# A patch-embedding product regrouped: eleven groups of 64 patches, one of 48 and one of 32

## The edit

Thirteen groups stay, with other sizes: groups 0 to 10 have 64 patches, group 11 has 48 (turns 88 to 93) and group 12 has 32 (turns 94 to 97). Group 10 does 16 pairs in each of turns 95 and 96 and none in turn 97, so that none are left behind the turns. Group 11 accumulates in bank 0 and group 12 in bank 1 (both used by `conv1` before), so neither waits for a `take`; group 11 waits for `low2` of 94 turns, where it waited for 96. The group 11 matmuls keep their shape, 64 columns of weights, of which 48 are used; those of group 12 have 32 columns where the last group had 16.

```diff
-NHG = -(-TOK // HG)
+NHG = 13
 GO = HG // NBAT
+OCT0 = [min(GO * G, OCTS - 4) for G in range(NHG)] + [OCTS]
+NTOK = [(OCT0[G + 1] - OCT0[G]) * NBAT for G in range(NHG)]
+LAST0 = OCT0[NHG - 1] * NBAT
...
+        def group(u):
+
+            return divmod(u, GO) if u < OCT0[NHG - 1] else (NHG - 1, u - OCT0[NHG - 1])
...
-            def product(G, s, pairs):
+            def product(G, s, pairs, bank=accp):
 
                 if pairs[0] == 0:
                     if isinstance(G, int) and G == 0:
                         pe.wait_ge(s_resc, NHG)
-                    pe.wait_ge(p_l2, G * GO + GO)
-                    need(pe, p_take, G * 4)
+                    pe.wait_ge(p_l2, OCT0[G + 1] if isinstance(G, int) else G * GO + GO)
+                    if bank is accp:
+                        need(pe, p_take, G * 4)
+                    else:
+                        pe.wait_ge(p_g1, 2 * OCTS)
...
             def last_product():
 
-                nt = TOK - (NHG - 1) * HG
+                nt = NTOK[NHG - 1]
                 pe.wait_ge(p_l2, OCTS)
-                pe.wait_ge(p_take, (NHG - 1) * 4)
                 for q0 in range(0, HALF, 4):
                     for j in range(4):
-                        pe.matmul(accp[32 * j:32 * j + nt, 0:2 * E], g2_h[0][:, q0 + j, 0:nt], wc[:, q0 + j, :, :],
+                        pe.matmul(PS[1][32 * j:32 * j + nt, 0:2 * E], g2_h[0][:, q0 + j, 0:nt], wc[:, q0 + j, :, :],
                                   start=(q0 == 0), stop=(q0 == HALF - 4), skip_group_check=True)
...
                 pairs = list(range(GO * c, GO * c + GO))
+                if u >= 95:
+                    pairs = list(range(32, 48) if u == 95 else range(48, 64) if u == 96 else ())
...
-                if ahead >= 0:
+                if not pairs:
+                    pass
+                elif ahead >= 0:
                     product(i * 2 + ahead, ahead % 2, pairs[:-1])
                     if 10 <= u < OCTS - 1:
                         images(n + 1)
                     product(i * 2 + ahead, ahead % 2, pairs[-1:])
...
             slots(pe, pe_step)
-            product(NHG - 3, 0, list(range(HALF // 2 - GO, HALF // 2)))
-            product(NHG - 2, 1, list(range(HALF // 2)))
+            product(NHG - 2, 1, list(range(HALF // 2)), PS[0])
             last_product()
...
                 if u >= 2:
-                    high2(n - 2, u % 2, (u - 2) // GO % 2, NBAT * ((u - 2) % GO), i * 2 + (u - 2) // GO)
+                    G, at = group(u - 2)
+                    high2(n - 2, u % 2, G % 2, NBAT * at, i * 2 + G)
...
             take(NHG - 3, NG - 2, 0)
-            take(NHG - 2, NG - 2, 1)
+            take(NHG - 2, NG - 2, 1, PS[0], NTOK[NHG - 2])
             last_take()
```

More of the change, by code:

```diff
@@ L383, in residual @@
                     for h in range(2 if g < NG - 1 else 1):
-                        tk = (2 * g + h) * HG
-                        nt = min(HG, TOK - tk)
+                        tk, nt = OCT0[2 * g + h] * NBAT, NTOK[2 * g + h]
                         w, m = ((xnT[:, k, tk:tk + nt], v_sb[:, k, :]) if k < KQ else
@@ L437, in product @@
                         q, at = 2 * i + h, slice(CH * h, CH * h + HG)
-                        pe.matmul(accp[at, 0:2 * E], g2_h[s][:, q, :], wc[:, q, :, :], start=(i == 0),
+                        pe.matmul(bank[at, 0:2 * E], g2_h[s][:, q, :], wc[:, q, :, :], start=(i == 0),
                                   stop=(i == HALF // 2 - 1), skip_group_check=True)
@@ L441, in product @@
                         q, at = 2 * i + h, slice(CH * h, CH * h + HG)
-                        mm = pe.matmul(accp[at, 0:E], g2_l[s][:, q, :], wc[:, q, 0, :], start=False,
+                        mm = pe.matmul(bank[at, 0:E], g2_l[s][:, q, :], wc[:, q, 0, :], start=False,
                                        stop=(i == HALF // 2 - 1), skip_group_check=True)
@@ L447, in last_product @@
             def last_product():
-                nt = TOK - (NHG - 1) * HG
+                nt = NTOK[NHG - 1]
                 pe.wait_ge(p_l2, OCTS)
-                pe.wait_ge(p_take, (NHG - 1) * 4)
                 for q0 in range(0, HALF, 4):
                     for j in range(4):
-                        pe.matmul(accp[32 * j:32 * j + nt, 0:2 * E], g2_h[0][:, q0 + j, 0:nt], wc[:, q0 + j, :, :],
+                        pe.matmul(PS[1][32 * j:32 * j + nt, 0:2 * E], g2_h[0][:, q0 + j, 0:nt], wc[:, q0 + j, :, :],
                                   start=(q0 == 0), stop=(q0 == HALF - 4), skip_group_check=True)
                     for j in range(4):
-                        mm = pe.matmul(accp[32 * j:32 * j + nt, 0:E], g2_l[0][:, q0 + j, 0:nt], wc[:, q0 + j, 0, :],
+                        mm = pe.matmul(PS[1][32 * j:32 * j + nt, 0:E], g2_l[0][:, q0 + j, 0:nt], wc[:, q0 + j, 0, :],
                                        start=False, stop=(q0 == HALF - 4), skip_group_check=True)
@@ L752, in keep_residual @@
                 for h in range(2 if g < NG - 1 else 1):
-                    nt = min(HG, TOK - (2 * g + h) * HG)
+                    nt = NTOK[2 * g + h]
                     dve.tensor_copy(res[CH * h:CH * h + nt, g, :], accp[CH * h:CH * h + nt, 0:E]).then_inc(s_resc, 1)
@@ L807, in coefs, with take @@
                 dve.tensor_tensor(gn[k][:, 1], beta[:, :, :], vv[:, 4], ALU.subtract).then_inc(p_gn, 1)
-            def take(G, g, s):
-                rg = res[CH * s:CH * s + HG, g if isinstance(g, int) else bass.ds(g, 1), :]
+            def take(G, g, s, bank=accp, nt=HG):
+                rg = res[CH * s:CH * s + nt, g if isinstance(g, int) else bass.ds(g, 1), :]
                 if not isinstance(g, int):
@@ L817, in take @@
                         dve.wait_ge(p_take, G * 4 + n)
-                    dve.scalar_tensor_tensor(rg, accp[CH * h:CH * h + HG, m * E:m * E + E], 1.0 / (S * S), rg,
+                    dve.scalar_tensor_tensor(rg, bank[CH * h:CH * h + nt, m * E:m * E + E], 1.0 / (S * S), rg,
                                              ALU.mult, ALU.add).then_inc(p_take, 1)
             def last_take():
-                nt = TOK - (NHG - 1) * HG
+                nt = NTOK[NHG - 1]
                 dve.wait_ge(p_acc, NHG)
@@ L826, in last_take @@
                     dve.wait_ge(p_take, (NHG - 1) * 4 + n)
-                    dve.scalar_tensor_tensor(res[0:nt, NG - 1, :], accp[32 * j:32 * j + nt, m * E:m * E + E], 1.0 / (S * S),
+                    dve.scalar_tensor_tensor(res[0:nt, NG - 1, :], PS[1][32 * j:32 * j + nt, m * E:m * E + E], 1.0 / (S * S),
                                              res[0:nt, NG - 1, :], ALU.mult, ALU.add).then_inc(p_take, 1)
@@ L895, in pool_step @@
                 if u >= 3:
-                    low2(n - 3, (u - 3) % 2, (u - 3) // GO % 2, NBAT * ((u - 3) % GO))
+                    G, at = group(u - 3)
+                    low2(n - 3, (u - 3) % 2, G % 2, NBAT * at)
             for u in range(-2, 0):
@@ L976, in tower @@
         block = ctx.enter_context(nc.Block())
-        cuts = sorted(set(range(0, TOK, GT)) | set(range(0, TOK, 128))) + [TOK]
-        PIECES = [(h_tok[t % GT:t % GT + e - t, t // GT, :], res[t % 128:t % 128 + e - t, t // 128, :])
-                  for t, e in zip(cuts, cuts[1:])]
+        cuts = sorted(set(range(0, TOK, GT)) | set(range(0, LAST0, 128)) | {LAST0}) + [TOK]
+        held = [(t // 128, t % 128) if t < LAST0 else (NG - 1, t - LAST0) for t in cuts]
+        PIECES = [(h_tok[t % GT:t % GT + e - t, t // GT, :], res[p:p + e - t, g, :])
+                  for t, e, (g, p) in zip(cuts, cuts[1:], held)]
         CONST = [(rows[:], a["rows"]), (wg[:], a["wg"]), (b2[:], a["b2"]), (iota[:], a["iota"])]
```

## The program it belongs to

```python
x = (x - mean) / (1e-06 + std)                  # per patch and channel, x: (784, 3, 16, 16)
x = _conv2d(x / math.sqrt(P), conv1_w, conv1_b) # 3 -> 64 channels
residual = x
x = gelu(_group_norm(x, gn1_g, gn1_b))
x = _conv2d(x, rconv1_w, rconv1_b)              # 64 -> 64
x = gelu(_group_norm(x, gn2_g, gn2_b))
x = _conv2d(x, rconv2_w, rconv2_b) + residual
x = _conv2d(x, proj_w, proj_b, stride=P, pad=0) # one embedding of 192 per patch
...                                             # attention, layer norm, experts, layer norm
```

## Baseline

| what | value |
|---|---|
| median of three runs | 1554.72 us (1553.11 to 1558.35) |
| profiled execution, its own time | 1556.76 us |
| span of the profile | 1555.0 us |
| TensorE (PE) busy | 1378.3 us, 89% of the span |
| VectorE (DVE) / ScalarE (ACT) / GpSimd (POOL) busy | 869.3 / 849.6 / 607.5 us |
| mean granted TensorE clock | 0.946 of full speed |

### Profiler output for the unedited kernel

One profiled execution on the slowest core, in us unless ns is written; L12 is line 12 of the kernel. 1 busy time (PEld: TensorE's weight loads), 2 busy tenths in 40 slices (PEclk: granted clock), 3 DMA queues, 4 the chain that ended last, 5 costly groups with the idle time before them and its releaser, 6 DMA issues. The chain is left out here.

```text
span 1555.0 us, 51185 instructions
## 1 busy us (share of the span) xinstructions
PE 1378.3 (89%) x20779; PEld 856.7 (55%) x20779; DVE 869.3 (56%) x2978; ACT 849.6 (55%) x1489; POOL 607.5 (39%) x311
## 2 busy tenths in 40 slices
PE   2999989989999899989998999999865488799995
PEld 1787755545555455545554555555644357466674
DVE  6555745555555555555555555655216635766765
ACT  5454436666776666657665767767312124435442
POOL 3000025666666666656665666666420000000000
PEclk9999989999999999999999999999976587799998
DMA  4757343434444434443443444443250010012100
GB/s 108 226 143 186 93 111 96 105 100 112 104 111 110 107 95 114 107 105 99 110 111 90 109 109 107 109 113 85 56 152 2 1 31 3 15 48 61 30 0 16
DMA packets 63483, 139.53 MB, mean 90 GB/s; under 512 B 13532, under 2 KB 20723, under 8 KB 63237
## 3 DMA queue, kind: packets, MB, share of 16 engines
q1 hardware_dynamic: 62132, 133.13, 33.0%
q10 hardware_dynamic: 1136, 3.31, 0.7%
HBM read 75.44 MB, written 10.48 MB: 55 GB/s over the span
## 5 line engine op out<-in xcount | busy, mean ns | idle before, releaser
L421 PE MATMUL bank<-imgs,r_h 64*64 64x450 f16 (+2 forms) x7056 | 408.2, 373 | 15.3 <-issue 11.0
L583 ACT ACTIVATE g<-bank,gn 128x256 f32<-128x256 f32 x392 | 189.4, 564 | 270.2 <-DVE gn L807 270.2
L871 POOL TENSOR_TENSOR vv<-vv,expo 128x8 f32<-128x8 f32 x101 | 165.4, 1637 | 414.1 <-DVE vv L794 414.1
L421 PEld LDWEIGHTS bank<-imgs,r_h 64*64 64x64 f16 x7056 | 192.4, 107 | 185.7 <-issue 62.1
L593 ACT ACTIVATE g2r<-bank,gn 128x256 f32<-128x256 f32 x392 | 250.2, 820 | 12.6 <-DMA g2s<-g2r 8.7
L877 POOL TENSOR_TENSOR imgs<-g,imgs 128x1024 f16<-128x1024 f32 x98 | 209.2, 2135 | 83.4 <-DVE gn L807 83.4
L438 PE MATMUL bank<-big,mid 128*64 128x384 f16 x1536 | 203.3, 328 | 21.8 <-ACT g2r L593 16.3
L883 POOL TENSOR_TENSOR mid<-g2s,mid 128x1024 f16<-128x1024 f32 x98 | 210.0, 2142 | 6.5 <-ACT mid L608 4.9
L767 DVE BATCH_NORM_STATS2 stat<-bank 128x6 f32<-128x256 f32 x392 | 139.4, 418 | 113.8 <-PE bank L421 113.7
L421 PE MATMUL bank<-imgs,r_l 64*64 64x480 f16 (+2 forms) x3528 | 202.9, 372 | 0.0
L442 PE MATMUL bank<-big,mid 128*64 128x192 f16 x1536 | 190.8, 246 | 0.0
(11 more groups left out here) (185 smaller groups left out, 1712.6 us busy)
## 6 DMA issues: line engine op xcount, KB each, us to landing
g2s<-g2r SPq DMA_DIRECT2D x392, 128.0 KB, 2.4
im<-x_dram SPq DMA_DIRECT2D x294, 134.7 KB
g<-in_proj SPq DMA_DIRECT2D x48, 256.0 KB, 4.3
w<-in_w SPq DMA_DIRECT2D x16, 576.0 KB, 5.2
z_dram<-g2s SPq DMA_DIRECT2D x96, 54.0 KB
mid<-z_dram SPq DMA_DIRECT2D x6, 864.0 KB, 10.4
x_dram<-big ACTq DMA_DIRECT2D x2, 1488.4 KB, 10.5
big<-in_x SPq DMA_DIRECT2D x3, 784.0 KB, 7.6
```

The source lines that it names most:

```text
L421: mm = pe.matmul(o[:, :, lo:hi, xl:xh], w[CH * r:CH * r + CH, t, :], img(s, part)[CH * r:CH * r + CH, 2 * h:2 * h + 2, lo + dy - 1:hi + dy ...
L583: op = act.activation(g1[s][:, k, :], c1p[s][k // 2][:, (k % 2) * PIX:(k % 2) * PIX + PIX], ACT.Gelu, bias=gn[s][:, 1, 0, k:k + 1], scale= ...
L871: pool.tensor_tensor(vv[:, 2], vv[:, 1], expo[:, 0:2 * QN].rearrange("p (l n) -> p l n", l=2), ALU.pow)\
```

## On the chip

Run time stayed within half a per cent, down by 0.37%.

The kernel now takes 1548.33 us (median of 17 runs, 1545.45 to 1555.67) where the kernel before, over 17 runs, took 1556.04. The ratio of the two is 0.9963 (95% interval 0.9950 to 0.9975): 5.8 us less, between 3.9 and 7.8 by the interval. The two medians lie 7.7 us apart and the two means 6.7, both inside that interval. The profiled execution spans 1545.7 us (before 1555.0); TensorE is busy 1372.7 us (before 1378.3), still 89%.

The account below looks back on a forecast made before the run. TensorE was taken to set the time at the end of the first part. That part ends 6.8 us earlier, with half a microsecond allowed for a slower restart, giving 1548.2 us, between 1545.5 and 1552.0.

Parts of the forecast that it names:

- 6.8 us off: End of the first part: the adds end at 1133.2 instead of 1140.0, and the transformer moves up unchanged.
- 0.5 allowed back: Last group: half a microsecond allowed for a slower restart behind 1.3 us of waiting.
- the two long waits: TensorE around group 11: 3.93 us idle for turn 95's low half, then the wait for the take; both go.
- the gap in turn 95: Before turn 96's convolution: eight pairs filled 2.0 of 3.02 us; eight more use up the gap, delaying turn 96 about 0.9 us.
- the slow pairs: Start of group 11: first pairs at half clock, 0.53 us a matmul, which the change removes.
- at once: Group 11 starts right behind the last convolution, near 1104.9, without idling; its 64 pairs (15.7 us) end near 1120.6.
- The delay of the last convolution: Turns 95 to 97: added pairs delay turn 96 about 0.9 us, turn 97 another 2.0; last convolution ends near 1104.9, not 1102.0.
- The chain of the last turn: Last turn, convolution to low half: 17.0 us, ready near 1121.9, now ending last.
- Last group and adds: End of the first part: matmuls cost 8.2 us, ending near 1130.1; adds end 3.05 us later at 1133.2.
- The counter-case: Turns 94 to 97: high half waits for group 10's product, low half some 7 us later, time stays 1555 us; same: 0.17.

## Looking back

### Why the prediction was right

The prediction was 1548.2 us, about 6.5 us off the 1554.7 it started from; measured were 1548.33 and a ratio of 0.9963 (0.9950 to 0.9975), 5.8 us less. Faster, to which it gave 0.80, is what came: the interval lies below 1. That forecast and median agree to 0.1 us is luck: the 1554.7 came from three runs, and over 17 runs the kernel before took 1556.04, 7.7 us more than the kernel after. The terms as written, 6.8 us off and 0.5 allowed back, give 1548.4 and not 1548.2, a slip of 0.2 us that changes nothing.

**The main cause.** The gain is idle time of TensorE that went away. The stretch in question, here the tail, runs from group 10's first matmul of turn 95 to the transformer's first copy out of `res`. Before the change TensorE stood still in it for 3.9 us until GpSimd had the low half of turn 95, for 1.7 us until VectorE had taken group 11 out of the one accumulation bank, and for 0.8 us in turn 95; and the first idle stretch was followed by matmuls of 0.53 instead of 0.33 to 0.35 us, 1.3 us more for that group. After the change one wait of 1.1 us is left. That makes 6.6 of the 7.0 us by which the tail shrank (54.89 to 47.87 us in the profiles). The prediction named the two long waits, the gap in turn 95 and the slow pairs, and put the gain at 6.8 us.

**It took the sizes and the banks together.** Before, group 11 was held by two things that ended 0.8 us apart: the low half of turn 95 (1109.92) and the take of group 10 (1109.15). From the trace of the kernel before, the first row being ScalarE's high half of turn 95:

```profile
1102.75 1.09 ACT L608 ACTIVATE mid<-g2s 128x1024 f16<-128x1024 f32 x1
1105.38 1.64 POOL L871 TENSOR_TENSOR vv<-vv,expo 128x8 f32<-128x8 f32 x1 [2.89 <-DVE vv L794]
1107.56 0.17 DVE L807 TENSOR_TENSOR gn<-beta,vv 128x8 f32<-128x8 f32 x1
1107.64 1.51 DVE L818 SCALAR_TENSOR_TENSOR res<-bank,res 64x192 f32<-64x192 f32 x4
1107.80 2.12 POOL L883 TENSOR_TENSOR mid<-g2s,mid 128x1024 f16<-128x1024 f32 x1 [0.79 <-DVE gn L807]
```

That they ended so close together is no accident. The take (L818) stands in VectorE's program behind the coefficients of turn 97 (L807), which were done at 1107.73, and the low half (L883) stands in GpSimd's program behind the power for these coefficients (L871) and a wait for them. What the two need themselves was there sooner: the high half at 1103.84, group 10's product at 1106.05 (1109.98 less the 3.93 us of idling). Moving the take and the low half ahead of the coefficients in both programs would be another way to shorten this wait, by estimate to the 1.5 us of the take itself; it was not tried.

With the banks alone changed, the low half still held group 11 (idle 3.94 us, tail 54.72); with sizes and pairs changed and the old bank kept, the take did (idle 7.29 us, tail 57.90, ratio 1.0005). The new sizes with neither the new banks nor the moved pairs were not run; an estimate from the run with the new sizes and banks, in which the take of group 10 ended 28.1 us into the tail, has group 11 begin later than the 24.6 us of before. The prediction let group 11 start "at once", which was right of the whole change; it did not say that neither part would do so alone.

**The delay of the last convolution.** The prediction let the added pairs cost 2.9 us, because eight of them fill a gap in turn 95, and put the last convolution's end 19.5 us into the tail (1104.9 on the clock of the trace before, in which the tail begins at 1085.40). It ended there: 1103.11 less 1083.59 is 19.52.

**The chain of the last turn.** It was put at 17.0 us from convolution to low half, ending 36.5 us into the tail; it took 16.8 us from its statistics at 1103.23 and ended at 36.41. The forecast that it would now hold the last group, by about 1.3 us, held too (1.06 us).

**Last group and adds.** Forecast 8.2 and 3.05 us, measured 8.07 and 3.05, with 32 columns of weights where there had been 16. The half microsecond allowed for a slow restart was not needed: behind 1.06 us of idling the matmuls took 0.35 us, and the granted clock was 1.00, the upper of its two levels, 2.4 GHz.

**The counter-case.** The prediction feared that the high half of turn 94, which now overwrites group 10's buffer, would hold up the transfers behind it. The hold is there, and slack covers it. ScalarE's timeline after the change:

```profile
1097.57 1.06 ACT L619 ACTIVATE mid<-g2s 128x1024 f16<-128x1024 f32 x1 [4.02 <-DMA g2s<-g2r]
1099.16 2.54 ACT L604 ACTIVATE g2r<-bank,gn 128x256 f32<-128x256 f32 x4 [0.54 <-DVE gn L819]
```

The high half begins at 1097.57, about 0.1 us after group 10's last matmul (the bracket names a transfer; the product is what ended there). The GELU behind it then waits 0.54 us more for its coefficients, so the hold delayed nothing. Moving the pairs is what keeps it so: with group 10 spread as before and all else changed, ScalarE idled 11.06 us for that product, the last group waited 2.24 us, and the tail was 50.27 us, 2.4 more. There the feared hold did pass down the chain, at about a third of the 7 us. These 2.4 us are shown by one profile only; the whole times do not tell the two kernels apart (ratio to before 0.9968 without the moved pairs, 0.9963 with them). Moving the pairs in the kernel before, alone, brought nothing that the times show (ratio 1.0000, 0.9983 to 1.0018), and its tail was longer (58.18 us).

**What stays open.** Ahead of the tail the six profiles differ by up to 5.4 us (it began between 1080.02 and 1085.40) with the same work, so whole times resolve differences of 2 us poorly; the split into parts rests on one profile of each kernel. The profile of the kernel before caught the shortest slow restart of four (17.23 us for group 11, where three other kernels that also start it from idling took 17.55 to 18.58), so its tail may be shorter than in most executions.

### What to carry to other kernels

Where the busiest engine stands still at a stage's end, list everything that its next instruction waits for, with the time at which each ended. Here two waits ended 0.8 us apart, and a trial that removed only one looked useless. Then look at what stands ahead of each in its engine's program: here it was the same thing for both. Cutting the last groups so that their inputs are ready, and giving each a free accumulation bank, added no work: TensorE did the same 860 matmuls in the tail. The Trainium skill's page "Perfetto Trace Analysis", section "Matmuls", says that independent matmul groups should rotate through different PSUM banks so that emptying one overlaps the next group's matmuls; the trace agrees (the 1.7 us wait for the take vanished), but with the banks alone TensorE still idled 3.94 us ahead of group 11, and a slow restart that was 1.4 us longer in that profile took up most of the rest: 54.72 us were left of 54.89.

### What the runs showed of the hardware

After idling of 3.9 to 8.0 us TensorE came back at the lower of its two clock levels (matmuls of 0.53 us, a pair of pixels every 0.48 us), after 1.1 to 2.2 us at the upper (0.34 to 0.35 us; a pair of pixels takes 0.24 us there). The cost of the slow restart did not follow the length of the idling: group 11, 15.92 us long at full clock, took 17.23 us after 3.93 us of idling, 18.58 after 3.94, 17.94 after 7.29 and 17.55 after 7.97. The granted clock of those four stretches was 0.92, 0.85, 0.88 and 0.90 of full speed, in this order. Each is one profile of another kernel. The Trainium skill's page "TensorE: Matmul & The Clock Gate", section "What's actually happening", says of a kernel's start that the number of matmuls at the lower clock varies from run to run of one kernel. No kernel here has two profiles that would show this itself, and these restarts lie inside a kernel; the four rows fit it, with losses of 1.3 to 2.7 us for equal work.
